# Fewer block transposes on TensorE for the first two tiles, more by DMA, and loads spread over two queues

**Profile.** How to read it: one execution, slowest core, us unless ns; L and a number is a source line. 1 busy time by engine, 2 the same in 40 slices (tenths; PEclk the granted TensorE clock), 3 DMA queues, 4 the chain that set the end, 5 groups by cost and what they waited for, 6 DMA issues and landing times.

```text
span 215.8 us, 3695 instructions
## 1 busy us (share of the span) xinstructions
PE 209.9 (97%) x1390; PEld 116.7 (54%) x1390; DVE 163.2 (76%) x288; ACT 51.5 (24%) x68; POOL 82.3 (38%) x108
## 2 busy tenths in 40 slices
PE   7899999999999999999999999999999999999993
PEld 6655555545555555555555555555568655546692
DVE  1897986099924999379999999999149149599984
ACT  4698979040002000002020020110020361100001
POOL 4447996010014000006666484664501502615350
PEclk9999999999999999999999999999999999999999
DMA  6999995999919700330010010100100100100010
GB/s 222 388 404 314 221 232 116 155 190 198 208 36 227 162 0 0 119 77 12 16 21 18 12 26 20 18 18 12 33 0 3 33 10 0 21 13 18 16 32 6
DMA packets 36009, 19.57 MB, mean 91 GB/s; under 512 B 32868, under 2 KB 33096, under 8 KB 35996
## 3 DMA queue, kind: packets, MB, share of 16 engines
q1 hardware_dynamic: 32798, 17.13, 33.8%
q0 software_dynamic: 1408, 1.44, 3.5%
q10 hardware_dynamic: 1790, 0.83, 1.4%
HBM read 11.83 MB, written 0.71 MB: 58 GB/s over the span
## 4 chain that ended last, share of the span: by engine, by line
PE 95%; DMA 2%; DVE 1%; ACT 1%; issue 0%; DVEq 0%
PE acc L788 85%; PE acc L870 4%; DMA A<-adj_dram 2%; PE acc L864 2%; PE tp L776 1%; PE acc L941 1%; PE acc L879 1%; PE acc L948 1%; PE acc L960 1%; ACT RT L385 0%; PE acc L952 0%; DVE RH L533 0%; DVE RH L541 0%; PE acc L801 0%; PE acc L877 0%
## 5 line engine op out<-in xcount | busy, mean ns | idle before, releaser
L788 PE MATMUL acc<-RH,RT 128*128 128x512 f16 (+3 forms) x651 | 143.2, 348 | 0.2 <-ACT RT L385 0.2
L788 PEld LDWEIGHTS acc<-RH,RT 128*128 (+1 forms) x651 | 62.8, 98 | 58.6 <-issue 0.7
L788 PE MATMUL acc<-RL,RT 128*128 128x512 f16 (+4 forms) x341 | 85.5, 347 | 0.0
L353 POOL DMA_INDIRECT row_b<-y_scratch,idx x44 | 50.4, 1145 | 82.2 <-DVE idx L642 69.0
L788 PEld LDWEIGHTS acc<-RL,RT 128*128 (+3 forms) x341 | 33.0, 97 | 30.4
L427 ACT ACTIVATE prod<-acc,t1s 128x1354 f32<-128x1354 f32 x8 | 11.1, 1386 | 56.7 <-PE acc L788 36.5
L619 DVE SCALAR_TENSOR_TENSOR prod<-A,c,prod 128x1354 f32<-128x1354 f32 (+1 forms) x9 | 14.5, 1609 | 13.3 <-ACT prod L427 7.2
L579 DVE SCALAR_TENSOR_TENSOR row_a<-A,row_b 128x1354 bf16<-128x1354 f32 (+1 forms) x11 | 16.5, 1563 | 7.1 <-DMA row_b<-col_scratch 7.1
L635 DVE TENSOR_TENSOR prod<-prod,row_a 128x1354 f32<-128x1354 f32 (+5 forms) x14 | 17.7, 1267 | 5.4 <-DMA row_a<-col_scratch 4.9
L579 DVE SCALAR_TENSOR_TENSOR row_b<-A,row_a 128x1354 bf16<-128x1354 f32 (+1 forms) x11 | 16.5, 1567 | 6.5 <-DMA row_a<-col_scratch 6.5
L519 DVE SCALAR_TENSOR_TENSOR RL<-A,rdS,RH 128x1354 f16<-128x1354 f32 (+1 forms) x11 | 18.2, 1657 | 3.8 <-ACT RH L370 3.3
(11 more groups left out here) (124 smaller groups left out, 150.3 us busy)
## 6 DMA issues: line engine op xcount, KB each, us to landing
A<-adj_dram SPq DMA_DIRECT2D x8, 677.0 KB, 11.7
row_a<-col_scratch SPq DMA_DIRECT2D x2, 677.0 KB, 5.1
row_b<-y_scratch,idx POOLq DMA_INDIRECT x44, 2.5
row_b<-col_scratch SPq DMA_DIRECT2D x1, 677.0 KB, 4.7
A<-adj_dram SPq DMA_DIRECT2D x2, 320.0 KB, 4.6
prod<-xt_dram SPq DMA_DIRECT2D x1, 384.0 KB, 4.5
A<-adj_dram ACTq DMA_DIRECT2D x1, 357.0 KB, 4.0
A<-adj_dram SPq DMA_DIRECT2D x1, 357.0 KB, 5.8
```

The source lines that it names most:

```text
L353: pool.indirect_dma_start(z[0:P, q % 2, k, :], None, y_dram[:, :], bass.IndirectOffsetOnAxis(ap=idx[0:P, q % 2, k:k + 1], axis=0)).then_in ...
L788: last = nc.tensor.matmul(acc[0:m, place, to:to + z_ - a], RT[0:rows_k, block_k, bass.ds(i * P, m)], moving[0:rows_k, k, a:z_], start=k == ...
```

**Old kernel.**

- time, median of 3 runs: 218.2 us (217.55 to 218.33)
- profiled execution, its own time: 217.81 us
- its span: 215.8 us
- TensorE matmul, busy: 209.9 us, 97%
- VectorE / ScalarE / GpSimd busy: 163.2 / 51.5 / 82.3 us
- granted TensorE clock: 1.0 of full speed
- chain that ended last: TensorE 95%, DMA 2%, VectorE 1%, ScalarE 1%
- largest DMA queue (q1): 32,798 packets, 17.13 MB, 33.8% of 16 engines

**Reference program.**

```python
def _laplacian(A):
    d = jnp.sum(A, axis=-1)
    dinv = 1.0 / jnp.sqrt(d)
    return A * dinv[:, None] * dinv[None, :]

def _poly(A, theta):              # theta has 2 entries
    t = jax.nn.sigmoid(theta)
    P = seg = jnp.eye(N)
    for i in range(theta.shape[0]):
        seg = seg @ A
        P = P + seg * t[i]
    return P

S = _laplacian(_poly(_laplacian(adj), theta))
rank = jnp.argsort(jnp.argsort(-S, axis=-1), axis=-1)
S = S * jnp.where(rank < 4, 1.0, 0.0)
out = _layernorm(x + S @ x @ W.T + b)
```

**Change tried.** TensorE transposes only blocks 0 and 1 of the high and of the low part of tiles 0 and 1: four fills of two blocks. Four DMAs transpose the rest, eight high and ten low blocks for each of the two tiles. SyncE issues them between the loads of tiles 3, 4, 5 and 6; the right half of tile 1 and the whole of tile 2 are now loaded on ScalarE's queue, behind a small activation. The products of tiles 0 and 1 and the projection of x are reordered, six idle matmuls are put in, the low part of tile 0 is made in two halves, and tile 2's products take the DMAs' blocks in the order high 0, high 1, low 0, low 1.

```diff
--- before.py
+++ after.py
@@ -39,8 +39,7 @@
 
     ORDER = [0, 1, 2, 3, 4, 5, 6, T - 1] + list(range(7, T - 1))
     at = {t: n + 1 for n, t in enumerate(ORDER)}
-    SENT = BH + 6
-    FILLS = [(0, 0, 8), (0, 8, SENT), (1, 0, 8), (1, 8, SENT)]
+    FILLS = [(t, b, b + NT) for t in range(NT) for b in (0, BH)]
 
     NLATE = 4
     NE = N - NLATE * P
@@ -63,7 +62,8 @@
     EPS = 1e-5
     WARM_UP = 12
     HY = T // 2 + 1
-    Y_CUTS = (4, 6)
+    Y_CUTS = (2, 4)
+    GAP = 6
     SPLIT = 64
     DUP = 48
     rows = lambda t: P if t < T - 1 else LAST
@@ -174,7 +174,8 @@
         tp_copied = sem("tp_copied")
         rt_landed = [sem(f"rt_landed{t}") for t in range(NT, T)]
         rt_ready = sem("rt_ready")
-        sent_landed = [sem(f"sent_landed{t}") for t in range(NT)]
+        hi_sent = [sem(f"hi_sent{t}") for t in range(NT)]
+        lo_sent = [sem(f"lo_sent{t}") for t in range(NT)]
         mixed_ready = sem("mixed_ready")
         dup_landed = sem("dup_landed")
         hi_own = sem("hi_own")
@@ -233,19 +234,36 @@
             sp.dma_start(A[:, 0, 0:HALF], adj[0:P, 0:HALF]).then_inc(left_landed[0], 16)
             sp.dma_start(xt_sb, x_t[:, :]).then_inc(small_landed, 16)
             sp.dma_start(A[:, 1, 0:HALF], adj[P:2 * P, 0:HALF]).then_inc(left_landed[1], 16)
-            sp.dma_start(A[:, 1, HALF:N], adj[P:2 * P, HALF:N]).then_inc(adj_landed[1], 16)
-            for t in ORDER[NT:]:
-                for a, z_ in [(0, P)] if t < T - 1 else [(0, SPLIT), (SPLIT, LAST)]:
-                    sp.dma_start(A[a:z_, t, :], adj[t * P + a:t * P + z_, :]).then_inc(adj_landed[t], 16)
+
+            def load(tiles):
+
+                for t in tiles:
+                    for a, z_ in [(0, P)] if t < T - 1 else [(0, SPLIT), (SPLIT, LAST)]:
+                        sp.dma_start(A[a:z_, t, :], adj[t * P + a:t * P + z_, :]).then_inc(adj_landed[t], 16)
+
+            def send_hi(i):
+
+                sp.wait_ge(hi_left, i + 1)
+                sp.wait_ge(hi_right, i + 1)
+                sp.dma_start_transpose(RT[:, NT:BH, i * P:(i + 1) * P], RH[:, i, NT * P:BH * P]).then_inc(hi_sent[i], 16)
+
+            def send_lo(i):
+
+                sp.wait_ge(lo_ready, at[i])
+                sp.wait_ge(mixed_ready, at[i])
+                sp.dma_start_transpose(RT[:, BH + NT:BH + BL, i * P:(i + 1) * P],
+                                       RL[:, i, NT * P:NL]).then_inc(lo_sent[i], 16)
+
+            load([3, 4])
+            send_hi(0)
+            load([5])
+            send_lo(0)
+            send_hi(1)
+            load([6])
+            send_lo(1)
+            load(ORDER[ORDER.index(6) + 1:])
             sp.dma_start(th[:, :], theta.partition_broadcast(P)).then_inc(theta_landed, 16)
             sp.dma_start(b_row[:, :], b.partition_broadcast(P)).then_inc(b_landed, 16)
-
-            def send_blocks(i):
-
-                sp.wait_ge(lo_ready, at[i])
-                sp.wait_ge(mixed_ready, at[i])
-                sp.dma_start_transpose(RT[:, SENT:BH + BL, i * P:(i + 1) * P],
-                                       RL[:, i, (SENT - BH) * P:NL]).then_inc(sent_landed[i], 16)
 
             def transpose_by_dma(i):
 
@@ -275,8 +293,6 @@
                     sp.wait_ge(rt_landed[i - NT], 32)
                     sp.sem_inc(rt_ready, 1)
 
-            send_blocks(0)
-            send_blocks(1)
             transpose_by_dma(2)
             transpose_by_dma(3)
             sp.wait_ge(lo_ready, at[T - 1])
@@ -382,13 +398,15 @@
 
             def copy_first(t):
                 act.wait_ge(tp_ready, 2 * t + 1)
-                nc.scalar.activation(RT[:, 0:8, t * P:(t + 1) * P], tp[:, 0, :].rearrange("p (b c) -> p b c", c=P),
+                nc.scalar.activation(RT[:, 0:NT, t * P:(t + 1) * P], tp[:, 0, 0:NT * P].rearrange("p (b c) -> p b c", c=P),
                                      ACT.Copy).then_inc(first_fill, 1)
 
             act.dma_start(A[:, 0, HALF:N], adj[0:P, HALF:N]).then_inc(adj_landed[0], 16)
-            act.dma_start(wt_sb, w_t[:, :]).then_inc(small_landed, 16)
             act.wait_ge(cols_set, 1)
             nc.scalar.activation(std[:, 0:1], rdS[:, 0:1], ACT.Copy)
+            act.dma_start(wt_sb, w_t[:, :]).then_inc(small_landed, 16)
+            act.dma_start(A[:, 1, HALF:N], adj[P:2 * P, HALF:N]).then_inc(adj_landed[1], 16)
+            act.dma_start(A[:, 2, :], adj[2 * P:3 * P, :]).then_inc(adj_landed[2], 16)
             left_sum(0)
             right_hi(0)
             copy_first(0)
@@ -520,6 +538,12 @@
                                                in1=RH[0:m, t, :], op0=ALU.mult, op1=ALU.subtract
                                                ).then_inc(lo_ready, 1)
 
+            def lo_half(t, a, z_, hi):
+
+                dve.wait_ge(hi, t + 1)
+                return nc.vector.scalar_tensor_tensor(out=RL[:, t, a:z_], in0=A[:, t, a:z_], scalar=rdS[:, t:t + 1],
+                                                      in1=RH[:, t, a:z_], op0=ALU.mult, op1=ALU.subtract)
+
             def fill(f):
                 i, b0, b1 = FILLS[f]
                 dve.wait_ge(tp_ready, f + 1)
@@ -542,16 +566,17 @@
                                         ALU.mult).then_inc(hi_left, 1)
 
             left_hi(0)
-            lo_part(0)
+            lo_half(0, 0, HALF, hi_left)
+            lo_half(0, HALF, N, hi_right).then_inc(lo_ready, 1)
             left_hi(1)
             fill(1)
-            lo_part(1)
             dve.wait_ge(y_ready, HY)
             nc.vector.tensor_copy(y_sb.rearrange("p (h j c) -> p j h c", h=2, c=C),
                                   y_acc.rearrange("p (j h c) -> p j h c", h=2, c=C)).then_inc(y_copied, 1)
-            fill(3)
+            lo_part(1)
             reciprocal_sum(2)
             own_hi(2)
+            fill(3)
             lo_part(2)
             reciprocal_sum(3)
             for n in range(3, T):
@@ -765,13 +790,11 @@
             def transpose_blocks(f):
 
                 t, b0, b1 = FILLS[f]
-                if f in (2, 4):
-                    pe.wait_ge(first_fill, f // 2)
-                elif f in (3, 5):
-                    pe.wait_ge(tp_copied, f // 2)
+                if f == 2:
+                    pe.wait_ge(first_fill, 1)
+                elif f == 3:
+                    pe.wait_ge(tp_copied, 1)
                 for j in range(b0, b1):
-                    if b0 == 0 and j == HALF // P:
-                        pe.wait_ge(hi_right, t + 1)
                     src = RH[:, t, j * P:(j + 1) * P] if j < BH else RL[:, t, (j - BH) * P:(j - BH + 1) * P]
                     last = nc.tensor.transpose(tp[:, f % 2, (j - b0) * P:(j - b0 + 1) * P], src, ident[:, :])
                 last.then_inc(tp_ready, 1)
@@ -805,35 +828,47 @@
             transpose_blocks(0)
             pe.wait_ge(small_landed, 32)
             project(range(Y_CUTS[0]))
+            pe.wait_ge(hi_right, 1)
             pe.wait_ge(first_fill, 1)
             product(0, 0, P, 0, 0)
+            project(range(Y_CUTS[0], Y_CUTS[1]))
             pe.wait_ge(lo_ready, at[0])
             product(0, 0, P, 0, 1)
             transpose_blocks(1)
-            project(range(Y_CUTS[0], Y_CUTS[1]))
+            project(range(Y_CUTS[1], HY))
+            for _ in range(GAP):
+                idle_matmul()
             pe.wait_ge(hi_left, 2)
             transpose_blocks(2)
-            product(0, 0, P, 1, 0)
             pe.wait_ge(tp_copied, 1)
             product(0, 0, P, 0, 2)
+            pe.wait_ge(hi_right, 2)
+            product(0, 0, P, 1, 0)
             product(0, 0, P, 1, 2)
+            pe.wait_ge(first_fill, 2)
+            pe.wait_ge(y_copied, 1)
+            product(1, 1, P, 0, 0)
+            product(1, 1, P, 1, 0)
+            product(1, 1, P, 0, 1)
             pe.wait_ge(lo_ready, at[1])
             transpose_blocks(3)
             product(0, 0, P, 1, 1)
-            pe.wait_ge(first_fill, 2)
-            pe.wait_ge(y_copied, 1)
-            for k in range(2):
-                product(1, 1, P, k, 0)
-                product(1, 1, P, k, 1)
+            product(1, 1, P, 1, 1)
             pe.wait_ge(tp_copied, 2)
-            for k in range(2):
-                product(1, 1, P, k, 2)
-            for k in (2, 3, 4, 5, 6, 7, T - 1, 8, 9):
+            product(1, 1, P, 0, 2)
+            product(1, 1, P, 1, 2)
+            pe.wait_ge(*hi_of(2))
+            pe.wait_ge(lo_ready, at[2])
+            for t in range(NT):
+                pe.wait_ge(hi_sent[t], 16)
+                product(t, t, P, 2, 0)
+                product(t, t, P, 2, 1)
+            for t in range(NT):
+                pe.wait_ge(lo_sent[t], 16)
+                product(t, t, P, 2, 2)
+            for k in (3, 4, 5, 6, 7, T - 1, 8, 9):
                 pe.wait_ge(*hi_of(k))
                 pe.wait_ge(lo_ready, at[k])
-                if k == SENT - BH:
-                    pe.wait_ge(sent_landed[0], 16)
-                    pe.wait_ge(sent_landed[1], 16)
                 if k == T - 1:
```

**After the run.** The kernel now needs 1.9% more time.

The changed kernel takes 221.94 us (221.84 to 222.12, 6 runs), the one before 217.66 us beside it: a ratio of 1.0192, 95% interval 1.0181 to 1.0203, or 4.28 us more. The forecast was 219.6 us.

A forecast was written before the change was run, and what follows sets the result against it. The prediction took TensorE to bound the kernel: a 2.9 us wait for tile 1's low blocks less 1.0 us gained gives 1.9 us slower, taken as 1.4 us for overlap, so 219.6 us, range 216.9 to 221.8.

The forecast's parts named there:

- what decides: TensorE, 97% busy, bounds the kernel; what counts is when it starts tile 2's products and whether it then runs on.
- the landing: In SyncE's queue, tile 1's low blocks, behind the loads, land at 22.3 us; TensorE wants them near 19.4 us.
- a wait of 2.9 us: TensorE, wanting tile 1's low blocks near 19.4 us, waits 2.9 us until they land at 22.3 us.
- The 1.5 us from the end of the queued work to the landing: In the DMA queue, low 1 is done at about 20.8 us and takes some 1.5 us to land.
- The sum: On TensorE, the wait of 2.9 us less the 1.0 us gained would be 1.9 us slower.
- the 1.0 us gained at the start: With 24 block transposes dropped and VectorE's copies shrunk, tile 2's products start near 16.4 us: 1.0 us gained.
- half a microsecond taken off for overlap: In the DMA queue, transposes and loads may overlap, so 1.9 us slower was taken as 1.4 us.
- the 1.4 us forecast: For the whole kernel, 1.4 us slower after allowing for overlap; slower was given a chance of 0.48.

**Why the prediction was wrong.**

**The main cause.** The last of the four new transposes, the low blocks of tile 1, came too late: it was issued at 16.78 us behind a load, landed at 22.8 us, and TensorE, which bounds the kernel, stood idle for 2.3 us from 20.53 us. Its source was there at 13.5 us; SyncE was held meanwhile for 2.50 us by issuing the transpose ahead of it and for 0.57 us by the load. After the gap it was granted half of its clock for some 3.5 us, which cost 1.7 us more. With 0.2 us of a later start that is 4.2 of the 4.28 us measured. Filling the gap with throwaway transposes, and nothing else, kept the clock at 1.00 and brought 1.96 us back (219.98 us), 0.36 of it because the products went on that much earlier; putting the blocks ahead of that one load made them land at 19.5 us and removed the gap. The Trainium skill says in "TensorE: Matmul & The Clock Gate", section "Terms", that the penalty is the time at the low clock times the share of pulses withheld; 3.5 us at half would be an estimated 1.75 us, and the trace agrees: 15 matmuls took 4.57 in place of 2.87 us.

**Right: what decides, and the landing.** The prediction held that TensorE bounds the kernel, that the blocks stand behind loads in one queue, and that tile 1's low blocks land at 22.3 us against a need at 19.4, a wait of 2.9 us. They landed at 22.8, the need was 20.53, the wait 2.3 us. The order and the cause of the wait were right; its size came near partly by luck, as both ends were too early. The 1.5 us from the end of the queued work to the landing came from no row either: a landing 4.0 us after the issue begins, less 1.6 us of issuing, leaves 2.4.

**Wrong: the clock was left out.** The sum counted a wait of nearly 3 us at its length. The low clock behind it was the largest missing term, 1.7 us by the pace of the matmuls and some 1.6 us by the run with the gap filled. No row of the kernel before could have given its size, since its clock stood at 1.0 all through; but that a gap of such a length might cost more than itself belonged at least in the range.

**Wrong: the 1.0 us gained at the start.** Dropping 24 block transposes was to let tile 2's products start at 16.4 instead of 17.45 us. They started at 17.66. TensorE did get to work early (the first product at 7.65 us in place of 8.62), but tile 2 was now loaded on ScalarE's queue, in turns with the loads of tiles 3 and 4 (82 packets of the one queue and 79 of the other from 9 to 11 us), and landed at 13.2 us: ScalarE had been waiting for it for 1.63 us. Its low part was ready at 17.56 us, later than before. The step that failed was to shorten VectorE's work ahead of that part without asking when the tile lands. With the moved loads alone, in the kernel before, tile 2 landed at 12.6 us, and its low part was 0.6 us late because tile 1's right half, moved too, was; the effect on the whole (218.01 us, ratio 0.9989 to 1.0025) can't be told from none. What delayed tile 2 from 12.6 to 13.2 us stays open.

**Wrong: half a microsecond taken off for overlap.** The sum came to 1.9 us slower and was cut to 1.4 on the thought that transposes and loads overlap. They did not in a useful way: the landing was 0.5 us later than worked out, not earlier. With the loads moved to the other queue, where overlap is possible, the first transpose took until 25.4 us and the kernel 228.89 us.

Together: to the 1.4 us forecast come 1.7 for the clock, 1.2 for the start (0.2 us late and not 1.0 early) and 0.5 for the overlap, and 0.6 goes for the shorter wait. That is 4.2 of the 4.28 us.

**Beyond the forecast: a second wait behind the first.** The change also delays the later loads and what stands behind them in SyncE's queue. The DMA copies that fill the free partitions of the last tile were issued from 35.2 us on, and from 31.1 before. With the products reordered so that the first gap vanished, TensorE waited for those copies near 39 us and the kernel still took 220.3 us; with the blocks ahead of the load of tile 6 it took 220.57 us, and the profiled execution waited near 103 us for a buffer that VectorE held (the three others were not profiled). So no order tried here made the change pay. The DMA engines may simply be full: in every 2 us from 6 to 22 us their share was 0.97 or more before and 0.79 or more in the changed kernel, so that blocks sent earlier push loads back. That 36 more blocks could not fit in any order is not shown. The late loads alone, held back in the kernel before, took 221.69 us. In the changed kernel as it stands this second wait costs nothing extra, as TensorE arrives 4 us late; what it would cost at the least, with all else right, stays open.

**What to carry to other kernels.**

Where TensorE bounds the kernel, price a wait as its length plus the half-clock stretch that may follow: here 2.3 us idle cost 4.0. Before moving work into a DMA queue, ask of each transfer what stands ahead of it, and also what it pushes back: take the first wait away on paper and look for the next. Transposes of small packets should not run beside bulk loads on another queue, for the queues take turns by packet.

**What the runs showed of the hardware.**

- An idle gap of TensorE does not set the clock by its length alone. In the brackets' count, 2.15 us near 20.5 us was followed by about 3.5 us at half of the clock, 2.59 us near 103 us by some 3 us of it; but 2.82 us near 39 us, with the loads held back in the kernel before, left the clock at 1.00. These are one profiled execution each. With the low blocks ahead of the load of tile 6, the execution with the low clock had a mean clock of 0.987 and took 222.31 us, three others of the same kernel 0.997 to 1.0 and at most 220.78.
- Throwaway transposes of 128 columns, 34 in 2.06 us, kept the clock at 1.00 over the same wait.
- Two hardware queues share the DMA engines by packets: 150 packets of either in 2 us, 0.72 MB for the one and 0.05 MB for the other.
- The issuer is held as well: with the loads on the other queue, issuing one transpose of ten blocks took 12.34 us; in the changed kernel it took 3.22 us for tile 0 and 1.35 us for tile 1.
